# Thirty-two unread bf16 products in three waits of TensorE, in a fused gated cross-attention and mixture-of-experts kernel

**Profiler page.** How to read it: one execution, slowest core, us unless ns; L and a number is a source line. 1 busy time by engine, 2 the same in 40 slices (tenths; PEclk the granted TensorE clock), 3 DMA queues, 4 the chain that set the end, 5 groups by cost and what they waited for, 6 DMA issues and landing times. The chain is left out here.

```text
span 448.0 us, 8001 instructions
## 1 busy us (share of the span) xinstructions
PE 389.1 (87%) x2755; PEld 331.2 (74%) x2755; DVE 261.1 (58%) x732; ACT 247.6 (55%) x507; POOL 136.3 (30%) x140
## 2 busy tenths in 40 slices
PE   1759995868889987999998999878999699999996
PEld 0325583536679776989787998767998589889996
DVE  0889434355733465832548624758883256765797
ACT  1012788437498649489567698543457156444332
POOL 4724200005301137102056101243448850000650
PEclk9999998779599999999999999969999989999999
DMA  5997800086011002011011020003336432321331
GB/s 145 304 328 237 106 3 0 7 244 194 1 25 25 3 0 48 2 25 25 2 24 26 2 48 1 2 13 104 97 86 209 155 106 94 95 72 50 95 106 49
DMA packets 30744, 35.38 MB, mean 79 GB/s; under 512 B 5712, under 2 KB 25792, under 8 KB 30448
## 3 DMA queue, kind: packets, MB, share of 16 engines
q1 hardware_dynamic: 26304, 28.11, 20.8%
q0 software_dynamic: 4400, 6.75, 6.8%
HBM read 25.61 MB, written 7.60 MB: 74 GB/s over the span
## 5 line engine op out<-in xcount | busy, mean ns | idle before, releaser
L1332 PE MATMUL bank<-kv,probs 128*128 128x128 f32 x512 | 67.2, 275 | 0.6 <-DVE ctxn L1826 0.5
L1332 PEld LDWEIGHTS bank<-kv,probs 128*128 128x128 f32 x512 | 62.4, 192 | 0.9 <-issue 0.9
L952 ACT ACTIVATE probs<-bank 128x512 f32<-128x512 f32 x64 | 37.0, 594 | 15.1 <-PE bank L1312 15.1
L1799 DVE TENSOR_REDUCE negm<-bank 128x2 f32<-128x512 f32 x64 | 41.4, 689 | 6.3 <-PE bank L1291 5.9
L1311 PE MATMUL bank<-Qs,Kh 128*128 128x256 f32 x128 | 38.7, 325 | 1.2 <-ACT probs L952 1.2
L1291 PE MATMUL bank<-Kh,Qs 128*128 128x256 f32 x128 | 31.4, 339 | 8.5 <-ACT fold_d L935 3.4
L667 POOL TENSOR_TENSOR W<-w_in,W 128x512 fp32r<-128x512 f32 x24 | 30.0, 1277 | 24.6 <-issue 24.5
L656 POOL TENSOR_SCALAR veps<-mv 128x2 f32<-128x2 f32 x12 | 3.1, 257 | 111.1 <-DVE mv L1543 111.1
L856 ACT ACTIVATE gu_all<-bank 128x512 bf16<-128x512 f32 x44 | 25.5, 594 | 16.3 <-PE bank L1115 16.1
L1012 ACT ACTIVATE gt<-bank 128x256 f32<-128x256 f32 x35 | 13.5, 385 | 37.4 <-PE bank L1472 20.8
L1312 PE MATMUL bank<-Qm,Kl 65*128 65x256 f32 x128 | 33.2, 282 | 0.0
(11 more groups left out here) (221 smaller groups left out, 917.7 us busy)
## 6 DMA issues: line engine op xcount, KB each, us to landing
Qm<-Qs SPq DMA_DIRECT2D x32, 128.0 KB
xs<-f3A SPq DMA_DIRECT2D x1, 2432.0 KB, 9.8
Qm<-xs SPq DMA_DIRECT2D x19, 128.0 KB, 2.1
ys<-y SPq DMA_DIRECT2D x19, 128.0 KB, 2.0
w_q<-in_wq SPq DMA_DIRECT2D x2, 1024.0 KB, 17.4
w_o<-in_woT SPq DMA_DIRECT2D x1, 2048.0 KB, 10.9
w_in<-in_L_ffn_Wg SPq DMA_DIRECT2D x8, 256.0 KB, 5.2
w_in<-in_L_ffn_Wu SPq DMA_DIRECT2D x8, 256.0 KB, 3.0
```

Source lines behind the costliest of these rows:

```text
L952: done(act.activation(flat(pT[:, n % 3]), bank1(b, FILL_ST + h)[:], ACT.Exp), "p_ready")
L1332: ins = pe.matmul(bank_v(b, h // 2)[:, at:at + P], pT[:, n % 3, lt, t * P:(t + 1) * P], kv_all[:, frm:frm + P], start=(lt == 0), stop=(lt ...
L1799: done(dve.tensor_reduce(negm[:, :, max_at(h)], rows(bank1(b, FILL_S + h)), AX.X, ALU.max, negate=True), "m_ready")
```

**Timings so far.**

| what | value |
|---|---|
| median of 3 runs | 450.91 us (450.35 to 451.27) |
| the profiled execution | 449.83 us, span 448.0 us |
| TensorE busy | 389.1 us (87%) |
| VectorE, ScalarE, GpSimd busy | 261.1, 247.6, 136.3 us |
| granted TensorE clock, mean of the span | 0.958 of full |
| the same, 70 to 80 us, and 80 to 90 us | 0.71, 0.78 |
| the same, 90 to 95, 95 to 100, 100 to 105 us | 0.96, 0.50, 0.86 |
| the same, 105 to 110, 110 to 115, 115 to 120, 120 to 125, 125 to 130 us | 1.00, 0.67, 0.50, 0.81, 1.00 |
| 8 records of L1240 (one folding product) at 76.25 us and at 86.41 us | 1.97, 1.08 us |
| 14 records of L1147 at 80.05 us; 10 of them at 148.17 us | 3.15, 1.25 us |
| 4 transposes of L1040 at 95.59 us and at 163.43 us | 1.11, 0.66 us |

**Task.**

```python
x = x + tanh(g_xattn[0]) * L0_xattn(ctx, ctx, masks, layernorm(x))   # softmax(q k / 8 * mask) used as weights on x's rows
x = x + tanh(g_ffn[0]) * L0_ffn(layernorm(x))                       # shared expert + 8 routed experts, top 2, bf16
x = x + tanh(g_xattn[1]) * L1_xattn(layernorm(x), ctx)              # 16 heads, low-rank keys with rope, row softmax
x = x + tanh(g_ffn[1]) * L1_ffn(layernorm(x))                       # 8 experts, top 2, clipped silu(g) * u
```

**Patch.** A helper writes n products of 512 columns into a PSUM bank and signals nothing. It is called ahead of three waits that stand in TensorE's stream: 14 products ahead of `k_split`, 12 ahead of the second batch's `f0_ready`, and 6 at the second head of the first batch's score products. Nothing reads what they leave in the banks. All other work stays as it was.

```diff
+            def unread(bk, n):
+
+                for _ in range(n):
+                    pe.matmul(bk[:], ident_b[:], flat(fTb[:]), start=True, stop=True)
+
...
             def ffn0(b):
                 yield
+                if b == 1:
+                    pe.wait_ge(S_["hsT_sb"], 2)
+                    unread(bank[0], 12)
                 pe.wait_ge(S_["f0_ready"], 2 * (b + 1))
...
                     elif n == 2:
+                        pe.wait_ge(S_["hsT_sb"], 2)
+                        unread(bank[0], 14)
                         pe.wait_ge(S_["k_split"], 2)
...
                 for h in range(NH):
                     par, pr = h % 2, h // 2
+                    if b == 0 and h == 1:
+                        unread(bank[4], 6)
                     bk = wait_fill1(pe, b, FILL_S + h)
```

**Estimate beforehand.** TensorE was taken to set the pace, at half clock after three waits; filling them gives 1.5, 2 and 2.5 us, 6 us in all, less about 1 us downstream: 446.0 us, range 443.3 to 449.6.

**Effect.** The edit saved 1.4% of the run time.

The changed kernel takes 443.7 us (median of 4 runs, 443.34 to 445.21), the kernel before 450.63 us beside it: a ratio of 0.9862 (95% interval 0.984 to 0.9884), or 6.2 us less (5.2 to 7.2). The mean granted clock of the profiled execution went from 0.958 to 0.988, and its span from 448.0 to 441.8 us.

The account below looks back on a forecast made before the run.

Parts of the forecast that it names:

- The products delay nothing: Unread products in TensorE's three waits: 14 take 3.1 us, 12 take 2.6, 6 take 1.3, each inside its wait.
- The first wait, with 14 products ahead of the third folding product, gives 1.5 us: TensorE's 4.24 us wait: faster work behind it gives about 2.5 us, counted as 1.5 because the clock may still fall.
- The second wait, ahead of the second batch's transposes, gives 2 us: TensorE's 3.26 us wait: shared products take 2.59 instead of 4.37 us and transposes give a little, 2 us.
- the third, in the score products, 2.5 us: TensorE's 1.62 us wait: at full clock VectorE's 1.29 us per pair of maxima would bound, giving about 2.5 us.
- Most is kept, about 1 us is lost downstream: Behind the third wait TensorE is busy almost without a gap, so of 6 us gained only about 1 is lost.
- Each wait is priced by itself and the prices are added: The three waits in TensorE's stream were sized separately and summed to 6 us, before about 1 us lost downstream.
- the strongest way to the other side: Remaining idle time drops TensorE's clock anyway, or moved work meets a new fall: 452 us; slower by over 0.2%, chance 0.06.

**Why the prediction was right, and what it sized wrongly.**

The main cause is TensorE's clock. With the same 32 products in the same places but 8 columns wide instead of 512, the kernel took 450.5 us, the time of before (ratio 1.0014, 0.9984 to 1.0043); with 512 columns it took 443.7 us (ratio 0.9862). In the profile before, the granted clock was at 0.50 in stretches behind the three waits, which is 1.2 of 2.4 GHz; after, it was 1.00 from 70 to 125 us, and the work there took 1.08 instead of 1.97 us, 2.01 instead of 3.15 and 2.59 instead of 4.37. The Trainium skill says in "TensorE: Matmul & The Clock Gate", section "What's actually happening", that throttled is the default state and that activity releases it. The traces agree: behind 0.51 us of work in the first wait of 4.2 us (8 columns) the clock was at 0.50, behind 2.97 us (512 columns) at 1.00.

Point by point:

- *The products delay nothing.* Right. They were estimated at 0.22 us each; the row that was given for it, ten products of 256 columns in 1.25 us, makes 0.25 when doubled, with which each filling would still have fitted its wait. Measured, 13 records took 2.97 us, 0.23 each, and each wait was still ended by the same engine as before, with 1.11, 0.67 and 0.27 us of idle left. The same page of the Trainium skill, section "Wait — 56ns, not 53.3ns?", gives 215.7 ns from start to start for 512 columns at full clock. The trace agrees: without the last record's own 0.379 us, the 12 steps in 2.97 us are 0.216 us each.
- *The first wait, with 14 products ahead of the third folding product, gives 1.5 us.* This term was mis-sized. 2.5 us had been worked out and cut to 1.5, because idle time stayed on both sides of the folding product and the clock might fall all the same. In the profiled execution it did not fall, and the stretch gave 2.6 us. That the 2.5 us came so near is in part luck: the 14 expert products behind the folding product took 2.01 us and not the 1.6 forecast, and the four shared products behind those, not counted, gave 0.6 us. The doubt had its ground: in two other profiled executions with the same 14 products the clock fell behind the folding product. With the other two fillings left out the stretch gave 1.6 us; with only the third left out (450.8 us, clock 0.55 between 80 and 90 us) it took 1.4 us longer than before.
- *The second wait, ahead of the second batch's transposes, gives 2 us, the third, in the score products, 2.5 us.* Right: 2.2 and 2.7 us. At full clock VectorE bounds the third stretch, with eleven row maxima back to back in 7.14 us.
- *Most is kept, about 1 us is lost downstream.* Right in size, by luck. Of 7.3 us at the end of the score products 7.2 were left at the last batch's output products; then the wait for the gathered rows was 2.58 us instead of 1.55. The run with 8 columns had 2.36 us there without any gain ahead of it, so this wait can be as long without a gain; whether the change itself lengthens it is not shown. The prediction had not named it.
- *Each wait is priced by itself and the prices are added.* For the three together the sum came near (6 us forecast, 7.5 in the three stretches); as a rule it fell. Alone, the fillings were worth 2.9 us (2.0 to 3.8), 1.8 us (0 to 3.6) and 0.1 us (-0.7 to 0.9); the first two together 2.8 us (1.8 to 3.8); all three 6.2 us (5.2 to 7.2). The single gains sum to 4.8 us, which is uncertain by some 2.2 us and so is not clearly below 6.2. What breaks the rule is the third filling: nothing alone, and 3.4 us (some 2.0 to 4.8) on top of the other two.

The traces, one execution of each kernel, show how this comes about. With the third wait filled alone its own stretch did become 2.7 us shorter, but everything behind it then came at other moments, and the clock fell in the second batch's score products and in the last batch's output products (8.60 instead of 5.92 us), where it had stayed up before. With the first wait filled alone, the work behind the third, still idle for 1.59 us, kept the full clock that it had lost before. So the strongest way to the other side, that moved work meets a new fall later, was real; it took the gain of the third filling alone, and not that of the whole change. Why a wait of the same length loses the clock in one execution and not in another was not settled by these runs.

**What to carry to other kernels.**

Where TensorE waits and the granted clock is at half behind the wait, compare the same kind of work at both clocks in the trace, and fill the wait with products that nobody reads, wide enough to be real work and short enough to end before the wait does: here 6.2 of 450.6 us, where 8-column products, and half as many products of 512 columns, gave nothing that could be measured. Fillings longer than the waits were not run. Judge such fillings together and over several runs, because a filling that ends one fall moves the work behind it, and another wait may then lose the clock.

**What the runs showed of the hardware that was not expected.**

Half-clock time and run time do not go together in a fixed proportion. A microsecond at half clock takes away half a microsecond of full clock, so the time at half clock is twice the missing share of the span. The kernel before had a mean granted clock of 0.958 in its profiled execution, which is 2 x 0.042 x 448.0 = 38 us at half clock; the one with half of the products had 0.972, 25 us by the same sum, and took as long (ratio 0.9992, 0.997 to 1.0014). The change had 0.988, 11 us, and was 6.2 us faster.

The same kernel loses its clock in different amounts from run to run: over 31 runs of the kernel before, the mean granted clock lay between 0.958 and 0.968 and the time between 447.92 and 451.48 us. The Trainium skill says in "TensorE: Matmul & The Clock Gate", section "What's actually happening", that one and the same kernel, not this one, counted 6, 11 or 14 slow products at its start in different runs. The mean clock of these 31 runs varies too; the slow products at their start were not counted.
